# A new order for the stages behind the table lookups of a DLRM tower

## The chip, the cores and the metric

The kernel runs on one core of a Trainium2 chip. The metric is the device time of one launch in microseconds; less is better. Three timed runs of the kernel before gave 176.47, 176.49 and 176.6 us (median 176.49). The profile is one further execution.

## The reference

For each of 512 samples, 26 table rows of 128 floats are looked up and put beside the sample's dense feature, which gives 27 vectors. The 351 dot products of all pairs, between two copies of the dense feature, go through three layers.

```python
e = jnp.stack([tbl_f[ids[:, f]] for f in range(26)], axis=1)
combined = jnp.concatenate([dense[:, None, :], e], axis=1)        # 512 x 27 x 128
pairs = jnp.einsum('bnd,bmd->bnm', combined, combined)[:, I, J]   # upper triangle
h = jnp.concatenate([dense, pairs, dense], axis=1)
h = jnp.maximum(h @ W_top1 + b_top1, 0.0)                         # 607 -> 512
h = jnp.maximum(h @ W_top2 + b_top2, 0.0)                         # 512 -> 256
y = h @ W_top3                                                    # 256 -> 1
```

## The kernel before

The samples are cut into 4 tiles of 128. `columns` in SBUF holds all 27 vectors of all samples, with the 128 features on the partitions. It is filled in two ways. Nine small tables (and a tenth for tiles 2 and 3 only) are looked up by a product with a one-hot matrix: `one_hot` q (L529) is 16 matmuls, for all tiles at once. The other rows are fetched by POOL's indirect DMAs, one for each table and tile (L360), 66 in all, and `gather` t, lot (L548) transposes up to four of them on PE. Both write one of three fill banks in PSUM, and ACT or DVE copies the bank into `columns` (`fill_copy`, L367; `copier`, L173, chooses the engine by what stands before the fill in the order).

Once the columns of a tile are there, `gram` t, half (L559) does 64 dot-product blocks, which run as 128 matmuls of 27 columns. Both halves fill `gram_banks`; DVE transposes them (L499) and packs the triangle (L504). `turn` t (L582) transposes the packed pairs on PE, and ACT copies them into `pairs` (L435). `layer1` t, m (L605) is one block of 128 units: the dense product (L602) and three products with the pairs (L611); ACT or DVE adds the bias and clips in pairs of blocks. `layer2` t, half (L615) is four products, `layer3` t (L631) two. In float32, each product of these layers runs as two matmuls. The last tile differs: its second gather loads come in lots of mixed tables, ACT helps with the packing, and its blocks have banks of their own.

Every engine works through the same list, `STAGES`, which `stages()` (L113) writes out by hand. An engine takes from each stage its own share and waits at semaphores for the others, strictly in this order, so the list sets the order of the work on PE, ACT and DVE. POOL has only the gathers, tile by tile; those of tile 3 wait for `mixed_ids` (L355), which DVE makes behind its last one-hot matrix (L485). SP has the direct transfers (L332 to L347): the tables and their spread ids, each behind the buffer that it reuses, then the dense features and weights, then, after a wait for the first half Gram (L342), the pair weights of layer 1 and the weights of layer 2, and at the end the output.

Of a fill, PE waits for the bank to be copied out (L527) and for the gathered rows (L553). Of a Gram, it waits for all copies of its tile (L567) and for DVE to have turned the Gram before (L569). Layer 1 waits for ACT's copy of the pairs (L609), layer 2 for the clipped blocks (L624), layer 3 for DVE's half of layer 2 (L633).

Of the kernel before, what the change touches and what calls it, by code (L numbers as in the profile page):

```python
# [46 lines left out]
WHOLE, PARTIAL_FROM = 9, 2  # L47
# [65 lines left out]
def stages():  # L113

    def fills(t, lots):  # L120
        return [("gather", t, lot) for lot in lots if lot < len(GATHER_LOTS[t])]

    def layer1(t, *blocks):
        return [("layer1", t, m) for m in blocks]

    lots = range(max(len(lots) for lots in GATHER_LOTS))
    order = []

    early = fills(0, lots) + fills(1, lots)
    for q in range(WHOLE):  # L130
        order.append(("one_hot", q))
        if q >= 1:
            order.append(early.pop(0))
    order.append(early.pop(0))

    order += [("gram", 0, 0), ("gram", 0, 1), *early, ("one_hot", WHOLE), *fills(2, lots[:1]), ("turn", 0)]

    order += [("gram", 1, 0), *fills(2, lots[1:2]), *layer1(0, 0, 1),
              ("gram", 1, 1), *layer1(0, 2, 3), *fills(2, lots[2:3]),
              ("turn", 1), ("layer2", 0, 0), *fills(2, lots[3:]), ("layer2", 0, 1)]  # L140

    order += [("gram", 2, 0), *layer1(1, 0, 1),
              ("gram", 2, 1), *layer1(1, 2, 3), *fills(3, lots[:1]),
              ("turn", 2), ("layer2", 1, 0), *fills(3, lots[1:2]), ("layer2", 1, 1),
              *layer1(2, 0, 1), ("layer3", 0), *fills(3, lots[2:3]), ("gram", 3, 0),
              *layer1(2, 2), *fills(3, lots[3:4]), *layer1(2, 3), *fills(3, lots[4:])]

    order += [("gram", 3, 1), ("layer2", 2, 0), ("layer2", 2, 1), ("dense", 3, 0),
              ("turn", 3), ("dense", 3, 1), ("dense", 3, 2), ("layer3", 1),
              *layer1(3, 0, 1, 2, 3), ("layer2_both", 3), ("layer3", 2), ("layer3", 3)]  # L150
    return order


STAGES = stages()
FILLS = [s for s in STAGES if s[0] in ("one_hot", "gather")]

# [40 lines left out]
def dlrm_tower(nc, ids_gather, ids_one_hot, dense_t, tables, gathered_tables, w_pairs, w_dense, w2, small, out):  # L197
# [4 lines left out]
    with ExitStack() as ctx:  # L202
        def sb(name, shape, dtype=f32):
            return ctx.enter_context(nc.sbuf_tensor(name, shape, dtype))
# [4 lines left out]
        def sem(name):  # L209
            return ctx.enter_context(nc.semaphore(name))  # L210
# [9 lines left out]
        one_hot = sb("one_hot", [P, ONE_HOT_RING, CHUNKS, BATCH], f32r)  # L220
        dense = sb("dense", [P, BATCH])
        columns = sb("columns", [P, BATCH, SLOTS])
        gram = sb("gram", [P, SLOTS, QUADRANT])
# [72 lines left out]
        gram_done = sem("gram_done")  # L296
# [17 lines left out]
        @block.sync  # L314
        def _(sp):
            def load_table(q):
                table = tables[ONE_HOT[q]].rearrange("(p c) d -> p (c d)", c=CHUNKS)
                even = ROW_PARTS // 16 * 16
                dst = table_raw[:, q % RAW_RING].rearrange("p c d -> p (c d)")
                if q >= RAW_RING:  # L320
                    sp.wait_ge(lo_ready, LO_PIECES * (q - RAW_RING + 1))
                sp.dma_start(dst[0:even, :], table[0:even, :]).then_inc(table_in[q % RAW_RING], 16)
                sp.dma_start(dst[even:ROW_PARTS, :],
                             table[even:ROW_PARTS, :]).then_inc(table_in[q % RAW_RING], 16)

            def load_spread_ids(q):
                if q >= IDS_RING:
                    sp.wait_ge(shifted_ready, q - IDS_RING + 1)
                sp.dma_start(spread_ids[:, q % IDS_RING, :], ids_one_hot[q:q + 1, :].partition_broadcast(P)
                             ).then_inc(spread_ids_in[q % IDS_RING], 16)  # L330

            sp.dma_start(gather_ids[:], ids_gather).then_inc(gather_ids_in, 16)  # L332
            load_spread_ids(0)
            sp.dma_start(consts[:], small).then_inc(consts_in, 16)
            for q in range(NQ):
                load_table(q)
                if q + 1 < NQ:
                    load_spread_ids(q + 1)

            sp.dma_start(dense[:], dense_t).then_inc(dense_in, 16)  # L340
            sp.dma_start(w_dense_parts[:], w_dense).then_inc(w_dense_in, 16)
            sp.wait_ge(gram_done, 1)  # L342
            sp.dma_start(w_pairs_sb[:], w_pairs).then_inc(w_pairs_in, 16)
            sp.dma_start(w2_sb[:], w2).then_inc(w2_in, 16)
            sp.wait_ge(y_ready, 1)
            sp.dma_start(out, y[:]).then_inc(out_written, 16)
            sp.wait_ge(out_written, 16)  # L347
# [367 lines left out]
```

## Time and profile before

| what | value |
|---|---|
| median of the timed runs | 176.49 us |
| profiled execution | 173.62 us |
| its span on the core | 171.7 us |
| PE busy | 99.9 us (58%) |
| POOL busy | 64.1 us (37%) |
| DVE busy | 55.2 us (32%) |
| ACT busy | 44.6 us (26%) |
| matmuls | 1483 |
| moved by DMA | 14.48 MB, mean 84 GB/s |

The busy time of an engine counts its instructions alone; the page's second section cuts the span into 40 slices of 4.3 us and gives the busy share of each in tenths:

```profile
PE   7499920020482100029999952211496899999995
...
POOL 3777777777777773000000047777000000000000
PEclk9969995555567555556999996555559999999999
DMA  4999994125241211005663001212083000000000
```

PE has three busy stretches: at the start, from about 77 to 100 us (the one-hot products) and from about 124 us on. POOL's two stretches are the gathers of tiles 0 to 2 and those of tile 3. PEclk is the granted TensorE clock: 9 is 2.4 GHz, 5 is 1.2 GHz.

### The profile page before, as it was taken

The page shows a single profiled execution, that of the slowest core. Times are in us where ns is not written, and L with a number is a line of the kernel's source. Part 1 is how long each engine was busy: PE and PEld are TensorE (multiplying, and loading weights), DVE is VectorE, ACT ScalarE, POOL GpSimd, SP SyncE. Part 2 cuts the span into 40 slices and gives each one's busy share as a digit, 9 for nine tenths or more (in the row PEclk, how much of TensorE's full clock was granted, in tenths as well). Part 3 has the DMA queues.
Part 4 walks back from the last instruction along what each step waited for, and adds up shares of the span by engine and source line. Part 5 has one row for each costly group of instructions (what it writes and reads, how often), then busy time and mean ns, then how long its engine had stood idle before and what let it go on. Part 6 is the DMA issues. An engine that isn't in the chain of part 4 may idle for free.

```text
span 171.7 us, 3411 instructions
## 1 busy us (share of the span) xinstructions
PE 99.9 (58%) x1483; PEld 82.2 (48%) x1483; DVE 55.2 (32%) x175; ACT 44.6 (26%) x70; POOL 64.1 (37%) x70
## 2 busy tenths in 40 slices
PE   7499920020482100029999952211496899999995
PEld 2177710010360000018878841110395899998994
DVE  2479800053000000049699940000040061521410
ACT  3347000040200000095777850000003331232121
POOL 3777777777777773000000047777000000000000
PEclk9969995555567555556999996555559999999999
DMA  4999994125241211005663001212083000000000
GB/s 88 270 251 254 248 252 113 52 65 156 54 116 49 58 46 46 0 2 184 180 174 128 2 19 46 61 46 61 15 227 83 4 4 4 4 4 4 4 0 0
DMA packets 6110, 14.48 MB, mean 84 GB/s; under 512 B 1872, under 2 KB 2000, under 8 KB 6096
## 3 DMA queue, kind: packets, MB, share of 16 engines
q1 hardware_dynamic: 3984, 9.94, 22.2%
q0 software_dynamic: 2112, 4.33, 9.2%
q8 instruction: 11, 0.18, 0.4%
q14 instruction: 3, 0.02, 0.0%
HBM read 14.26 MB, written 0.00 MB: 83 GB/s over the span
## 4 chain that ended last, share of the span: by engine, by line
PE 42%; another core or an unknown queue 31%; issue 15%; DMA 4%; ACT 4%; SPq 2%; DVE 1%
PE fill_bank L542 14%; PE gram_banks L577 10%; PE layer_bank L611 5%; DMA table_raw<-tbl 4%; PE fill_bank L555 4%; PE layer_bank L626 3%; PE layer_bank L602 2%; ACT columns L424 2%; ACT table_hi L405 1%; ACT shifted_ids L397 1%; PE fill_bank L611 1%; PE gram_banks L626 1%; PE layer_bank L637 1%; PE pairs_bank L589 1%
## 5 line engine op out<-in xcount | busy, mean ns | idle before, releaser
L360 POOL DMA_INDIRECT gathered<-gathered_tables,gather_ids x50 | 48.6, 973 | 17.2 <-issue 14.9
L424 ACT COPY columns<-fill_bank 128x512 f32<-128x512 f32 (+3 forms) x27 | 21.3, 809 | 99.5 <-remote 52.6
L542 PE MATMUL fill_bank<-one_hot,table_hi 125*128 125x512 f32 (+1 forms) x80 | 35.2, 458 | 15.7 <-issue 11.3
L542 PE MATMUL fill_bank<-one_hot,table_lo 125*128 125x512 f32 (+1 forms) x80 | 32.4, 419 | 2.4 <-issue 2.4
L473 DVE TENSOR_TENSOR table_lo<-table_raw,table_hi 125x256 fp32r<-125x256 f32 x40 | 14.3, 420 | 52.8 <-ACT table_hi L405 36.4
L360 POOL DMA_INDIRECT gathered<-gathered_tables,mixed_ids x16 | 15.3, 956 | 38.8 <-DVE mixed_ids L485 34.2
L555 PE MATMUL fill_bank<-consts,gathered 128*128 128x128 f32 x66 | 11.5, 296 | 30.1 <-ACT columns L424 17.5
L577 PE MATMUL gram_banks<-columns 128*27 128x27 f32 x1024 | 17.2, 198 | 20.3 <-issue 19.4
L463 DVE TENSOR_SCALAR one_hot<-shifted_ids 125x512 fp32r<-125x512 f32 (+1 forms) x80 | 27.2, 414 | 4.5 <-issue 4.5
L542 PEld LDWEIGHTS fill_bank<-one_hot,table_hi 125*128 125x128 f32 x80 | 18.6, 234 | 20.4 <-issue 17.0
L577 PEld LDWEIGHTS gram_banks<-columns 128*27 128x27 f32 x1024 | 13.9, 110 | 24.0 <-issue 23.0
L555 PEld LDWEIGHTS fill_bank<-consts,gathered 128*128 128x128 f32 x66 | 8.5, 152 | 32.4 <-ACT columns L424 18.5
L542 PEld LDWEIGHTS fill_bank<-one_hot,table_lo 125*128 125x128 f32 x80 | 17.7, 221 | 6.3 <-issue 3.2
L499 DVE STREAM_TRANSPOSE gram<-gram_banks 128x864 f32<-128x864 f32 x4 | 4.3, 1082 | 40.2 <-PE gram_banks L577 40.2
L405 ACT CAST table_hi<-table_raw 125x1024 fp32r<-125x1024 f32 x10 | 10.8, 1085 | 2.8 <-DMA table_raw<-tbl 2.8
L611 PE MATMUL layer_bank<-pairs,w_pairs_sb 126*128 126x128 f32 x78 | 10.8, 275 | 0.0
L611 PEld LDWEIGHTS layer_bank<-pairs,w_pairs_sb 126*128 126x128 f32 x78 | 9.8, 191 | 0.0
L397 ACT ACTIVATE shifted_ids<-spread_ids,consts 125x512 f32<-125x512 int32 (+1 forms) x10 | 7.0, 699 | 5.1 <-DMA consts<-small 3.8
L626 PE MATMUL layer_bank<-hidden,w_sb 128*128 128x128 f32 x48 | 6.3, 277 | 0.0
L646 PE MATMUL pairs_bank<-warm 128*128 128x512 bf16 x13 | 5.1, 578 | 1.2 <-DVE warm L454 1.2
L626 PEld LDWEIGHTS layer_bank<-hidden,w_sb 128*128 128x128 f32 x48 | 5.7, 192 | 0.0
L602 PE MATMUL layer_bank<-dense,w_dense_sum 128*128 128x128 f32 x26 | 5.4, 290 | 0.0
(36 smaller groups left out, 43.8 us busy)
## 6 DMA issues: line engine op xcount, KB each, us to landing
table_raw<-tbl SPq DMA_DIRECT2D x10, 448.0 KB
spread_ids<-ids_one_hot SPq DMA_DIRECT2D x10, 256.0 KB
gathered<-gathered_tables,gather_ids POOLq DMA_INDIRECT x50
w_pairs_sb<-w_pairs SPq DMA_DIRECT2D x1, 756.0 KB
table_raw<-tbl SPq DMA_DIRECT2D x10, 52.0 KB
w_dense_parts<-w_dense SPq DMA_DIRECT2D x1, 512.0 KB, 5.4
w_sb<-w SPq DMA_DIRECT2D x1, 512.0 KB, 7.2
dense<-dense_t SPq DMA_DIRECT2D x1, 256.0 KB, 4.6
```

What stands on the lines that cost most here:

```text
L360: pool.indirect_dma_start(out=gathered[:, t, k, :], out_offset=None, in_=gathered_tables, in_offset=bass.IndirectOffsetOnAxis(ap=rows, axi ...
L397: nc.scalar.activation(shifted_ids[0:ROW_PARTS, q % SPLIT_RING, first:], spread_ids[0:ROW_PARTS, q % IDS_RING, first:], ACT.Identity, bias ...
L405: copy(table_hi[0:ROW_PARTS, q % SPLIT_RING], table_raw[0:ROW_PARTS, q % RAW_RING]).then_inc(hi_ready, 1)
L424: copy(*fill_copy(k)).then_inc(copied["act"], 1)
L463: nc.vector.tensor_scalar(one_hot[0:ROW_PARTS, q % ONE_HOT_RING, c, first:], shifted_ids[0:ROW_PARTS, q % SPLIT_RING, first:], float(c), N ...
L473: nc.vector.tensor_tensor(table_lo[0:ROW_PARTS, q % SPLIT_RING, chunks], table_raw[0:ROW_PARTS, q % RAW_RING, chunks], table_hi[0:ROW_PART ...
L542: last = nc.tensor.matmul(fill_bank[k % FILL_BANKS][:, 0:BATCH - first], part[0:ROW_PARTS, q % SPLIT_RING, c, :], one_hot[0:ROW_PARTS, q % ...
L555: last = nc.tensor.transpose(fill_bank[k % FILL_BANKS][:, n * TILE:(n + 1) * TILE], gathered[:, t, f, :], ident)
L577: last = nc.tensor.matmul(gram_banks[s * QUADRANT:s * QUADRANT + SLOTS, bank_half, at * SLOTS:(at + 1) * SLOTS], columns[:, n, :], columns ...
L602: nc.tensor.matmul(layer1_sums(t, m), w_dense_sum[:, m * P:(m + 1) * P], dense[:, t * TILE:(t + 1) * TILE], start=True, stop=False)
L611: last = nc.tensor.matmul(layer1_sums(t, m), w_pairs_sb[:, jj, m * P:(m + 1) * P], pairs[:, jj, :], start=False, stop=(jj == JLOW - 1))
L626: product = nc.tensor.matmul(layer2_sums(t, half), w2_sb[:, k, half * P:(half + 1) * P], hidden1[:, k, :], start=(k == 0), stop=(k == UNIT ...
```

## The change

Two edits. SP no longer waits for the first half Gram ahead of the loads of the pair weights and of layer 2's weights. And the order of the stages behind the one-hot products of the nine tables is another one:

- The first half Gram of tile 0 comes ahead of tile 1's fourth lot of gathered rows, and the one-hot product of the tenth table stands between the two halves. Tile 1's last two lots follow, then tile 1's Gram, with tile 0's turn between and around it tile 0's layer 1.
- Layer 2 of tile 0, the turn and layer 1 of tile 1 and layer 3 of tile 0 are mixed with the four lots of tile 2. Before, the first of these lots stood ahead of tile 0's turn.
- Tile 2's two half Grams follow at once, with the halves of tile 1's layer 2 behind each. Layer 3 of tile 1, the turn and layers 1 and 2 of tile 2 are mixed with tile 3's lots. Layer 3 of tiles 1 and 2 no longer stands in the last group.
- Behind tile 3's second half Gram, all three dense blocks stand ahead of its turn, and layer 2 of tile 2 has gone from there.

```diff
-    order.append(early.pop(0))
-
-    order += [("gram", 0, 0), ("gram", 0, 1), *early, ("one_hot", WHOLE), *fills(2, lots[:1]), ("turn", 0)]
-
-    order += [("gram", 1, 0), *fills(2, lots[1:2]), *layer1(0, 0, 1),
-              ("gram", 1, 1), *layer1(0, 2, 3), *fills(2, lots[2:3]),
-              ("turn", 1), ("layer2", 0, 0), *fills(2, lots[3:]), ("layer2", 0, 1)]
-
-    order += [("gram", 2, 0), *layer1(1, 0, 1),
-              ("gram", 2, 1), *layer1(1, 2, 3), *fills(3, lots[:1]),
-              ("turn", 2), ("layer2", 1, 0), *fills(3, lots[1:2]), ("layer2", 1, 1),
-              *layer1(2, 0, 1), ("layer3", 0), *fills(3, lots[2:3]), ("gram", 3, 0),
-              *layer1(2, 2), *fills(3, lots[3:4]), *layer1(2, 3), *fills(3, lots[4:])]
-
-    order += [("gram", 3, 1), ("layer2", 2, 0), ("layer2", 2, 1), ("dense", 3, 0),
-              ("turn", 3), ("dense", 3, 1), ("dense", 3, 2), ("layer3", 1),
-              *layer1(3, 0, 1, 2, 3), ("layer2_both", 3), ("layer3", 2), ("layer3", 3)]
+    order += [("gram", 0, 0), ("one_hot", WHOLE), ("gram", 0, 1), *early,
+              ("gram", 1, 0), ("turn", 0), *layer1(0, 0, 1), ("gram", 1, 1), *layer1(0, 2, 3)]
+
+    order += [("layer2", 0, 0), ("turn", 1), *fills(2, lots[:1]), ("layer2", 0, 1), *fills(2, lots[1:2]),
+              *layer1(1, 0, 1), ("layer3", 0), *fills(2, lots[2:3]), *layer1(1, 2, 3),
+              *fills(2, lots[3:]), ("gram", 2, 0), ("layer2", 1, 0), ("gram", 2, 1), ("layer2", 1, 1)]
+
+    order += [("layer3", 1), *fills(3, lots[:1]), ("turn", 2), *layer1(2, 0, 1), *fills(3, lots[1:2]),
+              *layer1(2, 2, 3), ("gram", 3, 0), ("layer2", 2, 0), *fills(3, lots[2:3]), ("layer2", 2, 1),
+              *fills(3, lots[3:4]), ("layer3", 2), *fills(3, lots[4:]), ("gram", 3, 1),
+              ("dense", 3, 0), ("dense", 3, 1), ("dense", 3, 2), ("turn", 3),
+              *layer1(3, 0, 1, 2, 3), ("layer2_both", 3), ("layer3", 3)]
...
             sp.dma_start(w_dense_parts[:], w_dense).then_inc(w_dense_in, 16)
-            sp.wait_ge(gram_done, 1)
             sp.dma_start(w_pairs_sb[:], w_pairs).then_inc(w_pairs_in, 16)
```

## Rows read from the trace of the kernel before

**Rows 1.** The waits of all engines: engine, line, waited for: us in total, times, longest us

```profile
ACT columns L424 <- remote: 52.6, 3, 27.5
```

**Rows 2.** The windows view: busy time (instructions) by engine, PEclk, DMA share, GB/s

```profile
100.00:104.00 4.00, 1.63 (x67) 1.14 (x68) 0.80 (x3) 1.19 (x3) 2.92 (x3) 1.00 0.13 37
...
116.00:120.00 4.00, 0.66 (x4) 0.18 (x3) 0.00 (x0) 0.00 (x0) 3.09 (x4) 0.50 0.23 65
...
124.00:128.00 4.00, 4.00 (x123) 3.94 (x114) 2.00 (x10) 0.41 (x1) 0.00 (x0) 0.50 0.73 201
```

**Rows 3.** The timeline of POOL (start us, us, instruction): tile 3's first and last gather

```profile
100.47 1.15 POOL L360 DMA_INDIRECT gathered<-gathered_tables,mixed_ids  x1 [34.18 <-DVE mixed_ids L485]
...
119.39 0.94 POOL L360 DMA_INDIRECT gathered<-gathered_tables,mixed_ids  x1 [0.30 <-issue]
```

**Rows 4.** The timeline of PE: start us, us, instruction, count, idle before it

```profile
100.29 0.58 PE L577 MATMUL gram_banks<-columns 128*27 128x27 f32 x46 [0.48 <-ACT columns L424]
...
123.32 1.98 PE L577 MATMUL gram_banks<-columns 128*27 128x27 f32 x147 [0.50 <-issue]
...
132.32 0.24 PE L577 MATMUL gram_banks<-columns 128*27 128x27 f32 x2 [1.50 <-issue]
...
136.52 0.36 PE L577 MATMUL gram_banks<-columns 128*27 128x27 f32 x23 [0.58 <-issue]
...
141.79 1.26 PE L577 MATMUL gram_banks<-columns 128*27 128x27 f32 x128
...
144.97 1.39 PE L577 MATMUL gram_banks<-columns 128*27 128x27 f32 x128
...
158.65 1.95 PE L577 MATMUL gram_banks<-columns 128*27 128x27 f32 x128 [0.40 <-ACT columns L424]
```

**Rows 5.** The DMA queues on the page: the one that carries instructions

```profile
q8 instruction: 11, 0.18, 0.4%
```

**Rows 6.** The timeline of SP: the load of the pair weights

```profile
123.83 0.34 SPq L343 DMA_DIRECT2D w_pairs_sb<-w_pairs  x1
```

**Rows 7.** The windows view again, during the one-hot products

```profile
92.00:96.00 4.00, 4.00 (x21) 3.34 (x20) 4.00 (x13) 2.91 (x5) 0.00 (x0) 1.00 0.01 3
```

**Rows 8.** The chain after 123 us: start us, us without overlap, PE's pieces

```profile
139.30 0.33 PE pairs_bank L589 x3
139.63 0.89 PE layer_bank L626 x8
140.53 0.44 PE fill_bank L555 x4
...
144.14 0.22 PE layer_bank L602 x2
144.37 0.67 PE layer_bank L611 x6
...
153.12 0.34 PE layer_bank L637 x4
```

**Rows 9.** The timeline of ACT: fill copies, then the copy of the pairs

```profile
125.74 0.41 ACT L424 COPY columns<-fill_bank 128x128 f32<-128x128 f32 x1 [24.55 <-PE fill_bank L555]
...
139.34 0.66 ACT L424 COPY columns<-fill_bank 128x512 f32<-128x512 f32 x1 [3.74 <-PE fill_bank L555]
139.88 0.49 ACT L435 COPY pairs<-pairs_bank 126x384 f32<-126x384 f32 x1
```

**Rows 10.** The timeline of DVE: transposition, packing, layer 1, fill copy, layer 2

```profile
136.96 1.08 DVE L499 STREAM_TRANSPOSE gram<-gram_banks 128x864 f32<-128x864 f32 x1 [9.60 <-PE gram_banks L577]
138.08 0.91 DVE L504 COPY packed<-gram 128x6 f32<-128x6 f32 x9
138.91 0.61 DVE L511 TENSOR_SCALAR hidden<-layer_bank,consts 128x128 f32<-128x128 f32 x2
141.00 0.69 DVE L495 COPY columns<-fill_bank 128x512 f32<-128x512 f32 x1 [1.49 <-PE fill_bank L555]
141.89 0.35 DVE L516 TENSOR_SCALAR hidden<-layer_bank,consts 128x128 f32<-128x128 f32 x1 [0.20 <-PE layer_bank L626]
```

## The prediction

> **What bounds the kernel now.** I read the waits first. Their longest entry is ACT's fill copy, which sat 52.6 us in three waits whose releaser the profile does not name [rows 1]. They lie in the first 74 us, while POOL issues its first 50 gathers. The change leaves every instruction of that stretch as it is, so I take it as it stands.
>
> The windows come next, for the stretch from 100 us, where the order written out in `stages()` begins to differ. From 100 to 104 PE still starts 67 matmuls, from 116 to 120 only 4, and PEclk falls to 0.50, the 1.2 GHz level; after 124 PE is busy all the time [rows 2]. POOL's last 16 gathers run from 100.47 to 120.33 [rows 3]. The timeline of PE says what starves: the Gram of tile 0, half 0, starts at 100.29, gets 46 matmuls through at once, and the last of its 128 go with the burst at 123.32 (19 of the 147 there; the other 128 are half 1) [rows 4]. So 63 matmuls of about 10 ns took 22 us, and the idle time before them is put down to "issue", not to a wait. The kernel is thus bound by PE being starved while POOL gathers, and then, from 123.32, by PE itself: its last matmul ends at 169.64, 46.3 us later. The idle gaps above 0.1 us in that stretch are 1.50, 0.58 and 0.40 us [rows 4], 2.5 us together. A reordering there can give back those 2.5 us at most, and can lose as much as it puts PE behind its own results.
>
> Two of the gaps have an odd place: inside a Gram, with nothing to wait for. I counted instructions from the first resumption, 132.32, to the second, 136.52: 2 Gram matmuls, 4 transpositions of a fill, 32 of layer 1 in matmuls and weight loads, and 105 Gram matmuls, each with its weight load, and two semaphore waits: 4 + 8 + 32 + 210 + 2 = 256. The queue that carries instructions moved 11 packets of 0.18 MB, so 16 KB each [rows 5]. I read both gaps as PE running out of instructions, one block of 256 at a time; the block between them took 4.2 us. Another block, counted on, runs from the 60th matmul of the Gram at 141.79 (142.4 us) to the 43rd of that at 144.97 (145.4), with only 0.13 us lost (1.39 against 1.26 us) [rows 4]. So a block takes at least 3.1 to 4.2 us. A half's Gram is itself 256 instructions that run in 1.2 us.
>
> The Trainium skill (Runtime: NRT & Kernel Launch, Instruction fetch mechanics) says that each engine refills its instruction memory in 16 KiB blocks of 256 instructions and that the cost of crossing a boundary is "mostly hidden". The block size agrees with the trace; "hidden" does not, at 1.50 and 0.58 us. By the page's rule the block terms below would be nothing; what that gives from rows is the first rival.
>
> **The weight loads.** Without the wait, SP issues the two loads right behind the dense weights instead of at 123.83 [rows 6]. From 92 to 96 us the DMAs move 3 GB/s [rows 7], so 1.27 MB has an idle place before the gathers start at 100.47, at the 201 GB/s of the window from 124 us [rows 2] in 6.3 us. PE first needs them after 132 us in either kernel, and SP has nothing else queued but the output. Cost 0. Bounds: the 1.50 us gap fell into their transfer, so up to 1.5 us could come back; on the other side they come just ahead of the starved stretch, and a fifth more of its 22 us would be 4.4 us. I take 0 since PE ran without a gap through the table transfers before 92 us.
>
> **The starved stretch.** Ahead of it the change only takes away 4 transpositions (tile 1's fourth lot); the first Gram waits for the copy of the last one-hot product either way, so it starts at 100.29 again, and POOL starts on the same `mixed_ids`. I let it end at 123.3 again: cost 0; the 4 transpositions come back behind it, 0.44 us [rows 8].
>
> **PE's work after it.** Summed from the chain's pieces, each stage at the duration of its like: before 43.8 us. After 43.3: the same stages plus the 0.44, less what the last layer 3 no longer carries (its half lies in an earlier gap) and less the extra 0.2 to 0.3 us that a stage takes right behind certain others. Pieces: transposing pairs 0.33, layer 2 half 0.89, fill 0.44, layer 1 block 0.22 + 0.67, layer 3 0.34 [rows 8].
>
> **PE's idle time after it**, by the new order; two ACT copies in a row end 1.0 us after the fill (0.54 to the start of the second, 0.41 for it) [rows 9], DVE has turned and packed a Gram 2.05 us after its last product, 136.9 to 138.99 [rows 10]:
> a. Gram of tile 1 right behind its last two lots: the copies, 1.0.
> b. Pairs of tile 0 turned, then layer 1 at once: ACT's 0.49 copy and 0.1 of signals less the 0.22 dense block is 0.4; here a block boundary falls too (the same stages came before, less one fill and the turn of tile 0), and 3.1 us from the last one ends 1.0 later: 1.4.
> c. Boundary at the 114th matmul of tile 1's second half: after a stalled block the next takes 4.2, of which layer 1 (1.56) and the Gram (1.07) fill 2.6: 1.6.
> d. Layer 2 of tile 0 waits in its middle for DVE, which turns, packs and then does two blocks (0.61): 0.25.
> e. Gram of tile 2 right behind its last lot, whose copy DVE makes behind two blocks of layer 1: 0.61 + 0.69 + 0.2 - 0.44 = 1.0.
> f. Boundary early in each half of tile 2's Gram: 3.1 less Gram 1.2 and layer 2 1.1: 0.9.
> g. Layer 3 of tile 1 needs layer 2's half 1 from DVE, behind the turning of tile 2: 2.05 + 0.35 + 0.1 - 1.1: 1.4.
> h. Layer 1 of tile 2: fill copy and pairs copy on ACT end 1.07 after the fill, PE has 0.55: 0.6.
> i. The last lots of tile 3: 0.1, and the 0.4 of before [rows 4].
> j. Tile 3's end. Before, layer 2 of tile 2 covered DVE; now only three dense blocks (0.67) do: 1.8 - 0.9 = 0.9, and 0.6 for the pairs' copy.
> k. Last layer 3 without tile 2's to fill the wait: 0.45.
> Sum 10.7 us. Waits on PE's queue hold everything behind them, and each of these is on PE, the path.
>
> Total: 43.3 + 10.7 - 43.8 - 2.5 = 7.7 us more. The profiled execution took 173.62 us (span 171.7 and 1.9 around it), so it would be 181.3. The three timed runs have a median of 176.49, 2.9 above; I add the difference to that: **184.2 us**. The terms with blocks (1.0, 1.6, 0.9) go from 0 to about 1 more each with a 4.2 us block; the rest from two thirds to all of it. So 180 to 187.5 for this case.
>
> **Rivals.**
> Fetching stays hidden: b, c and f lose 3.5, and 180.7 us results. For it: the 0.13 us of the block from 142.4. Against: two gaps exactly 256 instructions apart. Chance 0.20.
> The early weights feed the starved stretch. The long ACT waits of [rows 1] came in a stretch with gathers and table loads together. For it: that row; against: the loads should be through by 99. 4.4 us more: 188.6. Chance 0.11.
> Faster: the starved stretch gets shorter. What PE carries into it is less by four transpositions, and nobody names what starves it. If its end hangs on what is queued at its start and not on POOL's last gather, it shrinks; each matmul in it cost 0.36 us (22.4 / 63). It decides from 7.7 us of the 22, that is 21 matmuls; half of the stretch gives 176.49 + 7.7 - 11 = 173.2. Against: PE resumes 3 us after POOL is done, and the same stages stand in it. Chance 0.17.
> No change: the gaps fill, as PE starts weight loads ahead. The sum of all new gaps must stay under 3 us, against eleven places. 176.5, chance 0.05.
> The forecast: 0.47.
>
> About 0.2% (0.35 us) is what the measurement tells from none. Faster 0.17, same 0.05, slower 0.78. The range leaves out most of the faster case and the upper part of the worst: 176 to 188.5.
>
> **What would show it.** Right: the first Gram again from 100.3 to 123.8; the weights landed before 100; PE's last matmul near 177.3 and idle time of 10 us after 123.3; gaps of some 1.5 us inside Grams, 256 instructions apart; layer 3 of tile 1 waiting for DVE at L516; the turn of tile 3's pairs waiting for DVE and ACT. Wrong: a first Gram that is through before 120, PE's idle time after it below 5 us, or a stretch of starvation at another place, such as under the layers.

## The result

The changed kernel is slower. Its ten runs have a median of 184.59 us (183.37 to 185.94), the kernel before 176.48 us (172.7 to 177.42). The ratio is 1.0641 with a 95% interval of 1.0575 to 1.0707. The ten runs of before fall into two groups, 172.7 to 174.2 and 176.5 to 177.4, and the ratio compares with the lower one; that is why it says 6.4% while the medians stand 4.6% apart. The profiled execution took 185.26 us with a span of 183.1; before it was 173.62 and 171.7.

The page of the changed kernel, its span and its PE line of the 40 slices:

```profile
span 183.1 us, 3411 instructions
...
PE   7599900205620000399998421119777987698694
...
PEclk9969995555755555559999655555899999999969
```

The three busy stretches are there again. The last one is longer and has holes, where before it showed nines almost throughout. The waits view (engine, line, what it waited for, us in total, times, longest) puts the early stretch where it was in [rows 1]:

```profile
ACT columns L418 <- remote: 52.0, 3, 29.6
...
PE gram_banks L571 <- issue: 19.9, 23, 1.9
```

ACT's three long waits come to 52.0 us against 52.6, and PE's idle time ahead of Gram matmuls with no releaser to 19.9 against 19.4. So what changed stands behind 100 us. The timeline of PE shows it (start, us, instruction, count, idle time before it and what ended it; the line numbers are 6 below those of before):

```profile
100.77 0.58 PE L571 MATMUL gram_banks<-columns 128*27 128x27 f32 x46 [0.92 <-ACT columns L418]
...
123.85 0.48 PE L571 MATMUL gram_banks<-columns 128*27 128x27 f32 x18 [0.50 <-issue]
...
131.31 1.27 PE L571 MATMUL gram_banks<-columns 128*27 128x27 f32 x128 [0.93 <-ACT columns L418]
...
134.31 0.94 PE L605 MATMUL layer_bank<-pairs,w_pairs_sb 126*128 126x128 f32 x6 [1.02 <-ACT pairs L429]
...
138.03 0.30 PE L571 MATMUL gram_banks<-columns 128*27 128x27 f32 x14 [0.82 <-issue]
...
141.02 0.71 PE L620 MATMUL layer_bank<-hidden,w_sb 128*128 128x128 f32 x4 [0.26 <-DVE hidden L505]
...
149.59 1.26 PE L571 MATMUL gram_banks<-columns 128*27 128x27 f32 x128 [0.91 <-issue]
...
153.03 1.14 PE L571 MATMUL gram_banks<-columns 128*27 128x27 f32 x113 [0.85 <-issue]
...
156.56 0.60 PE L631 MATMUL layer_bank<-consts,hidden 128*128 128x1 f32 x4 [1.30 <-DVE hidden L510]
...
157.82 0.39 PE L596 MATMUL layer_bank<-dense,w_dense_sum 128*128 128x128 f32 x2
158.74 0.94 PE L605 MATMUL layer_bank<-pairs,w_pairs_sb 126*128 126x128 f32 x6 [0.53 <-ACT pairs L429]
159.51 0.39 PE L596 MATMUL layer_bank<-dense,w_dense_sum 128*128 128x128 f32 x2
...
168.71 1.95 PE L571 MATMUL gram_banks<-columns 128*27 128x27 f32 x128 [0.40 <-ACT columns L418]
...
172.47 0.54 PE L583 MATMUL pairs_bank<-consts,packed 128*126 128x128 f32 x3 [0.95 <-DVE packed L498]
173.58 3.85 PE L605 MATMUL fill_bank<-pairs,w_pairs_sb 126*128 126x128 f32 x18 [0.57 <-ACT pairs L429]
...
180.49 0.58 PE L631 MATMUL layer_bank<-consts,hidden 128*128 128x1 f32 x4 [0.33 <-ACT hidden L439]
```

The first Gram starts at 100.77 and gets 46 matmuls through at once, as at 100.29 in [rows 4], and its last 18 go at 123.85: the starved stretch is the same one, moved by 0.5 us. The gaps below it are new idle time, but for the 0.40 at 168.71, which [rows 4] have too. The 0.91 ahead of 149.59 has no engine's name in the view; DVE's copy of the last lot, which that Gram needs, ends just before it:

```profile
148.81 0.68 DVE L489 COPY columns<-fill_bank 128x512 f32<-128x512 f32 x1
```

From the end of that half Gram to PE's last matmul there are 56.7 us (124.33 to 181.07); before, 45.8 us (123.79 to 169.62). This stretch is what the experiments below are compared by, since the time ahead of it varies from one execution to the next: the first Gram started anywhere from 98.1 to 101.4 us in kernels with the same instructions ahead of it.

### The profile page after: what moved, and what is told of

Same layout as the page of the kernel before. It is cut to its first block, busy times and chain, and to the rows that moved or that the text cites. A ratio compares the mean times of both kernels' runs of the same rounds, so it can differ in the third digit from the quotient of the medians.

```text
span 183.1 us, 3411 instructions
## 1 busy us (share of the span) xinstructions
PE 105.1 (57%) x1483; PEld 85.1 (47%) x1483; DVE 55.7 (30%) x176; ACT 44.3 (24%) x69; POOL 64.3 (35%) x70
## 4 chain that ended last, share of the span: by engine, by line
PE 39%; another core or an unknown queue 28%; issue 16%; ACT 6%; DVE 5%; DMA 4%; SPq 2%
PE fill_bank L536 13%; PE gram_banks L571 9%; PE layer_bank L605 4%; DMA table_raw<-tbl 4%; PE fill_bank L549 4%; PE layer_bank L620 3%; ACT columns L418 2%; PE fill_bank L605 2%; DVE gram L493 2%; DVE packed L498 1%; ACT table_hi L399 1%; ACT shifted_ids L391 1%; PE layer_bank L631 1%; PE layer_bank L596 1%
## 5 line engine op out<-in xcount | busy, mean ns | idle before, releaser
L418 ACT COPY columns<-fill_bank 128x512 f32<-128x512 f32 (+3 forms) x26 | 20.8, 814 | 94.4 <-remote 52.0
L536 PE MATMUL fill_bank<-one_hot,table_hi 125*128 125x512 f32 (+1 forms) x80 | 35.1, 455 | 14.7 <-issue 10.6
L536 PE MATMUL fill_bank<-one_hot,table_lo 125*128 125x512 f32 (+1 forms) x80 | 33.6, 435 | 2.4 <-issue 2.4
L571 PE MATMUL gram_banks<-columns 128*27 128x27 f32 x1024 | 17.3, 199 | 22.1 <-issue 19.9
L536 PEld LDWEIGHTS fill_bank<-one_hot,table_lo 125*128 125x128 f32 x80 | 18.6, 232 | 6.6 <-issue 3.3
L620 PE MATMUL layer_bank<-hidden,w_sb 128*128 128x128 f32 x48 | 6.9, 283 | 0.3 <-DVE hidden L505 0.3
L640 PE MATMUL pairs_bank<-warm 128*128 128x512 bf16 x13 | 5.7, 630 | 1.2 <-DVE warm L448 1.2
```

The lines of the kernel that those rows point to most:

```text
L418: copy(*fill_copy(k)).then_inc(copied["act"], 1)
L536: last = nc.tensor.matmul(fill_bank[k % FILL_BANKS][:, 0:BATCH - first], part[0:ROW_PARTS, q % SPLIT_RING, c, :], one_hot[0:ROW_PARTS, q % ...
L571: last = nc.tensor.matmul(gram_banks[s * QUADRANT:s * QUADRANT + SLOTS, bank_half, at * SLOTS:(at + 1) * SLOTS], columns[:, n, :], columns ...
L620: product = nc.tensor.matmul(layer2_sums(t, half), w2_sb[:, k, half * P:(half + 1) * P], hidden1[:, k, :], start=(k == 0), stop=(k == UNIT ...
```

## The experiments

The theory: the order of the stages costs the time, because PE comes to stages whose inputs DVE, ACT or the instruction fetch have not delivered. The rivals: the early weight loads do it, by feeding the starved stretch; or the gaps inside Grams are traffic or a moment in time, and not blocks of instructions.

**The order alone** (`e1_order`): the changed kernel with the removed line put back.

```diff
+            sp.wait_ge(gram_done, 1)
             sp.dma_start(w_pairs_sb[:], w_pairs).then_inc(w_pairs_in, 16)
```

> The changed kernel with SP's wait for the first half Gram put back; only the order of the stages is new. If the order costs the time: as slow as the changed kernel, 8 to 11 us over the kernel before, with the same gaps (PE idle some 9 us behind 124 us), since the loads land by 132 us and layer 1 needs them only from 132 to 134 us; at most 0.5 us more. If the early loads feed the starved stretch: 3 us or more of the loss goes.

Measured: median 183.43 us, ratio 1.0633 (1.0486 to 1.078), against 1.0641 for the whole change. The gaps of the changed kernel are all there; one is larger:

```profile
132.25 0.94 PE L606 MATMUL layer_bank<-pairs,w_pairs_sb 126*128 126x128 f32 x6 [1.76 <-issue]
...
171.50 2.27 PE L606 MATMUL fill_bank<-pairs,w_pairs_sb 126*128 126x128 f32 x18 [0.57 <-ACT pairs L430]
```

The wait ahead of layer 1 of tile 0 is 1.76 us here and 1.02 with the early loads. So the order alone makes the loss. Whether the early loads give a little back there is less certain: two kernels below that load as early wait 1.38 and 0.87 us at this place, and the two ratios are the same within their intervals.

**The loads alone** (`e2_load`): the kernel before without `sp.wait_ge(gram_done, 1)`.

> The kernel before without that wait; only the loads are earlier. If the order costs the time: within 0.5 us of the kernel before; should the 1.50 us gap inside the first half of tile 1's Gram have come from the weights' transfer, it shrinks here by up to 1.5 us; if it is a block of instructions that comes late, it stays near 1.5. If the early loads cost: the starved first half Gram ends later than 123.8 by 3 us or more.

Measured: median 171.26 us against 173.46 on the same chip. Of its ten runs one took 166.44 us and the others 169.38 to 172.34; the thirteen of before took 171.68 to 176.96, so the size of the gain, 2.2 us, is rough. The first half Gram ends at 123.8, as before, so the starved stretch isn't fed. The two gaps shrink, though I had them at their size:

```profile
130.93 0.23 PE L576 MATMUL gram_banks<-columns 128*27 128x27 f32 x2 [1.06 <-issue]
...
134.85 0.36 PE L576 MATMUL gram_banks<-columns 128*27 128x27 f32 x23 [0.31 <-issue]
```

1.50 and 0.58 us of [rows 4] have become 1.06 and 0.31, 0.7 us less. They come at the same matmuls, so they are late blocks, and with the weights under way the blocks came later. Another 0.9 us of this execution is TensorE's clock: PEclk averages 0.71 over 124 to 128 us where [rows 2] have 0.50, and that is not the loads' doing as far as any run shows.

**Block boundaries moved** (`e3_shift`): the changed kernel with 32 tiny products behind the warm-up, where PE waits anyway.

```diff
+            for _ in range(32):
+                nc.tensor.matmul(pairs_bank[:, 0:16], warm[:, 0:P], warm[:, 0:16], start=True, stop=True)
```

> The changed kernel with 32 tiny extra products (16 columns, one weight load each, 64 instructions) behind PE's warm-up, where PE waits anyway. If the gaps inside Grams are blocks of 256 instructions that arrive late: they move 64 instructions, that is 32 matmuls, ahead. The gap behind the 114th matmul of tile 1's second half comes behind the 82nd, that behind the 15th of tile 2's second half falls into layer 2 or the end of the first half and shrinks to 0.5 us or less, and the 1.02 us ahead of layer 1 of tile 0 falls to 0.2 to 0.6. Time: 0.5 to 1.5 us less than the changed kernel. If they come from traffic or from a moment in time: they stay at the 114th and the 15th matmul.

```profile
134.04 1.04 PE L571 MATMUL gram_banks<-columns 128*27 128x27 f32 x101 [0.93 <-ACT columns L418]
135.38 0.40 PE L571 MATMUL gram_banks<-columns 128*27 128x27 f32 x27 [0.30 <-issue]
...
138.59 1.27 PE L571 MATMUL gram_banks<-columns 128*27 128x27 f32 x128
...
155.48 0.32 PE L571 MATMUL gram_banks<-columns 128*27 128x27 f32 x17 [0.98 <-issue]
```

The gaps moved. Tile 1's first half now breaks behind its 101st matmul (0.30 us). Its second half runs through: the boundary behind the 82nd must be there, but that block came in time, so the gap that I expected at this place is missing. In tile 2's second half the gap stands behind the 111th matmul (17 of 128 are left). That is exact too: the next boundary after the one at the 15th lies 256 instructions on, and 64 come off, 30 + 256 - 64 = 222 instructions or 111 matmuls with their loads. The gap ahead of layer 1 fell from 1.02 to 0.34. The gaps add up to 7.9 us, 1.1 less than in the changed kernel, and PE needed 54.0 us behind the first half Gram, 2.7 less (1.6 of them are a clock that fell in the changed kernel's execution, as shown further down). So in this stretch the 0.5 to 1.5 us expected are there. In the launch they are not: the median is 185.38 us, ratio 1.0646. This execution's first Gram started at 103.8, 3.0 us later; why, no run shows. The place of the gaps is settled; a saving in the whole time is not shown.

The same on the faster order (`e8_before_shift`): the kernel of `e2_load` with these 32 products.

> The kernel before without SP's wait and with the 32 tiny products behind the warm-up, which put every block boundary 64 instructions earlier. If the two gaps in tile 1's Gram are late blocks: the boundaries come behind the 94th matmul of the first half and the 73rd of the second, each asked for earlier than before, and at least one of the gaps (1.06 and 0.31 us with the early loads alone) is gone: 0.3 to 1.4 us less than with the early loads alone. If they are not, both stay where they were.

```profile
143.09 1.18 PE L576 MATMUL gram_banks<-columns 128*27 128x27 f32 x117 [0.75 <-issue]
...
146.81 0.72 PE L610 MATMUL layer_bank<-pairs,w_pairs_sb 126*128 126x128 f32 x5 [1.13 <-issue]
```

Both old gaps are gone, and two new ones stand here: behind the 11th matmul of tile 2's second half (117 of 128 are left), where the count for [rows 4] had put a boundary at the 43rd and 32 come off, and 256 instructions later inside layer 1. The time is 173.0 us against 172.23 before, ratio 1.0123 (1.0048 to 1.0199), so the 0.3 to 1.4 us expected below the early loads alone are not there: the gaps are 2.3 us together, 1.8 in `e2_load`. A boundary has to fall somewhere every 256 instructions; moved away from one Gram, it lands in the next.

**The end of the kernel before** (`e4_tail`): layer 2 and layer 3 of tile 2 back behind tile 3's last half Gram.

```diff
-              *layer1(2, 2, 3), ("gram", 3, 0), ("layer2", 2, 0), *fills(3, lots[2:3]), ("layer2", 2, 1),
-              *fills(3, lots[3:4]), ("layer3", 2), *fills(3, lots[4:]), ("gram", 3, 1),
-              ("dense", 3, 0), ("dense", 3, 1), ("dense", 3, 2), ("turn", 3),
-              *layer1(3, 0, 1, 2, 3), ("layer2_both", 3), ("layer3", 3)]
+              *layer1(2, 2, 3), ("gram", 3, 0), *fills(3, lots[2:3]),
+              *fills(3, lots[3:4]), *fills(3, lots[4:]), ("gram", 3, 1),
+              ("layer2", 2, 0), ("layer2", 2, 1), ("dense", 3, 0), ("turn", 3), ("dense", 3, 1), ("dense", 3, 2),
+              *layer1(3, 0, 1, 2, 3), ("layer2_both", 3), ("layer3", 2), ("layer3", 3)]
```

> The changed kernel with the end of the kernel before: layer 2 of tile 2 behind tile 3's last half Gram, one dense block ahead of the turn, layer 3 of tile 2 at the end. If DVE and ACT set the end of tile 3: the idle time of 0.95 ahead of the turn and 0.33 ahead of the last layer 3 is gone, that of 0.57 ahead of layer 1 falls to 0.2, and, PE being busy, its clock doesn't fall to 0.50 under tile 3's layer 1, which then takes 2.2 us and not 3.85: 3 to 4 us less than the changed kernel in all. If the clock falls for another reason, only 1.5 to 2 us are gained and the 3.85 us stay.

```profile
166.74 1.95 PE L571 MATMUL gram_banks<-columns 128*27 128x27 f32 x128 [0.88 <-ACT columns L418]
...
171.78 2.28 PE L605 MATMUL fill_bank<-pairs,w_pairs_sb 126*128 126x128 f32 x18
```

Measured: median 181.24 us, 2.2 below `e1_order` on the same chip; three of its four runs took 181.1 to 181.9 us and one 177.35. PE needs 53.0 us behind the first half Gram, 3.7 less than in the changed kernel, of which 1.6 are that clock again. No gap stands ahead of the turn or of layer 1 any more. The wait for the last lots grew from 0.40 to 0.88, since layers 2 and 3 no longer stand between them. Tile 3's layer 1 took 2.28 us and not 3.85. That part of the expectation is not shown, however: in `e1_order` it took 2.27 us behind the same gaps of 0.95 and 0.57. The clock had fallen to 0.50 in the profiled execution of the changed kernel and stayed at 1.00 there. The windows of the two (us; busy time and count of PE, PEld, DVE, ACT, POOL; PEclk; DMA share, GB/s), the changed kernel's first:

```profile
174.00:176.00 2.00, 2.00 (x12) 2.00 (x11) 0.00 (x0) 0.37 (x1) 0.00 (x0) 0.50 0.00 0
```

```profile
174.00:176.00 2.00, 2.00 (x21) 2.00 (x20) 0.52 (x2) 0.00 (x0) 0.00 (x0) 1.00 0.00 0
```

So 1.6 us of the distance between the two profiles first compared is a clock that fell in one execution, and not a part of the change that every execution pays.

**PE's waits filled** (`e7_spaced`): `e4_tail` with three stages moved.

```diff
-              *layer1(1, 0, 1), ("layer3", 0), *fills(2, lots[2:3]), *layer1(1, 2, 3),
-              *fills(2, lots[3:]), ("gram", 2, 0), ...
+              *layer1(1, 0, 1), ("layer3", 0), *fills(2, lots[2:3]), *fills(2, lots[3:]),
+              *layer1(1, 2, 3), ("gram", 2, 0), ...
-    order += [("layer3", 1), *fills(3, lots[:1]), ("turn", 2), *layer1(2, 0, 1), *fills(3, lots[1:2]),
+    order += [*fills(3, lots[:1]), ("turn", 2), *fills(3, lots[1:2]), ("layer3", 1), *layer1(2, 0, 1),
```

> The changed kernel with the end of the kernel before and three stages moved so that PE has work while DVE and ACT finish: tile 2's last lot ahead of tile 1's second pair of layer 1 blocks, tile 3's second lot behind tile 2's turn, layer 3 of tile 1 behind both. If PE's waits for results make the loss: the gaps of 0.91, 1.30 and 0.53 us and those at the end are gone and 2 to 3 us more are saved than by the end alone (which takes 3). If block boundaries or the early loads make it: less than 1 us more.

```profile
150.84 1.14 PE L571 MATMUL gram_banks<-columns 128*27 128x27 f32 x113 [0.80 <-issue]
...
154.12 0.55 PE L583 MATMUL pairs_bank<-consts,packed 128*126 128x128 f32 x3 [0.61 <-DVE packed L498]
...
162.90 1.95 PE L571 MATMUL gram_banks<-columns 128*27 128x27 f32 x128 [0.87 <-ACT columns L418]
```

Measured: median 177.78 us, ratio 1.039 (1.0308 to 1.0471). Of the 0.91, 1.30 and 0.53 us nothing is left but 0.61 ahead of the turn, which now comes while DVE still packs. Behind the first half Gram PE needs 50.6 us, 2.4 less than `e4_tail`, inside the 2 to 3 expected. Against the 45.8 of before, 4.8 us remain; the gaps that still stand (0.92, 0.87, 0.81, 0.26, 0.80, 0.61, 0.87) add up to 5.1, with 2.5 in the kernel before. The theory holds as far as it was tried: leaving the fallen clock out, filling the waits, here and in `e4_tail`, has brought back 4.5 of the 9.3 us that the order lost, and most of the waits left are those that no stage was moved into. They explain 2.6 of the 4.8 us that remain; the other 2.2 no gap shows.

**What starves the first Gram** (`e5_norows`): the kernel before without POOL's last 16 gathers. It leaves out fetching tile 3's rows and takes tile 0's in their place, so it computes something else.

> The kernel before with POOL's last 16 gathers left out; tile 3 transposes tile 0's rows instead. If PE is starved because POOL gathers: tile 0's first half Gram runs its 128 matmuls in some 1.3 us instead of 23.5, and the whole takes 21 to 22 us less. If the first Gram is slow by itself (its banks, its weights, what PE carries into it): it stays at 20 us or more.

```profile
100.90 1.46 PE L576 MATMUL gram_banks<-columns 128*27 128x27 f32 x152 [0.49 <-ACT columns L422]
104.35 1.07 PE L576 MATMUL gram_banks<-columns 128*27 128x27 f32 x104 [1.99 <-issue]
...
110.85 0.38 PE L588 MATMUL pairs_bank<-consts,packed 128*126 128x128 f32 x2 [2.70 <-issue]
...
114.68 0.29 PE L576 MATMUL gram_banks<-columns 128*27 128x27 f32 x2 [2.26 <-issue]
```

The first half Gram takes 1.2 us instead of 23.5 (its 128 matmuls and 24 of the next half stand in the row of 152). So it is POOL's gathering that starves PE. The whole took 158.14 us in its one run, against a median of 172.23 on the same chip: 14 us less and not 21 to 22. PE needs 51.7 us behind that half Gram, 5.9 more than before. Most of this went to late blocks, 1.99, 2.70 and 2.26 us, since the Grams now follow each other at full speed. Behind them the clock fell as well: PEclk is 0.50 from 115 to 119 us, and the fill and two blocks of layer 1 behind 114.68 took 4.7 us with the end of the Gram, where they took 2.5 before. The weights, which SP starts at the end of that half Gram, are under way beside the fetches. That they alone make these stalls so long is not shown, as the next experiment has two over 2 us without them.

**The gathers in one go** (`e6_early_ids`): `e2_load` with the mixed ids made behind DVE's first one-hot matrix.

> The kernel before without SP's wait, and with DVE making the mixed ids behind its first one-hot matrix, so that POOL's 66 gathers run in one go to about 87 us. If starvation follows the gathers and ends some us behind them: ACT's long waits last to 93 to 95 us instead of 73, the first Gram takes 1.3 us, and the two cancel: 0 to 4 us less than the kernel before. If what is late in the first stretch has another cause than the gathers: ACT resumes near 73 us as before, and 15 us or more are gained.

```profile
61.23 1.17 ACT L423 COPY columns<-fill_bank 128x512 f32<-128x512 f32 x1 [30.97 <-remote]
...
95.58 1.17 ACT L423 COPY columns<-fill_bank 128x512 f32<-128x512 f32 x1 [21.19 <-remote]
```

ACT's long waits last to 95.6 us, 8 us behind the end of POOL's last gather at 87.3, as the first theory had it; the first Gram takes 1.2 us; the ratio is 0.9935 (0.9837 to 1.0033). The 20 us only moved. Here, too, the Grams run at full speed and meet late blocks, with the weights already in place (the DMAs move 4 GB/s from 120 to 124 and from 127 to 131 us):

```profile
123.18 1.07 PE L576 MATMUL gram_banks<-columns 128*27 128x27 f32 x104 [2.15 <-issue]
...
130.49 0.24 PE L576 MATMUL gram_banks<-columns 128*27 128x27 f32 x2 [2.11 <-issue]
```

**The gathers beside the last one-hot products** (`e9_ids_after7`, `e9_ids_after6`, `e9_ids_after5`, `e9_ids_after6_wait`): `e2_load` with the mixed ids made behind the matrix of table 7, 6 or 5, and once with SP's wait.

```diff
                 make_one_hot(q)
+                if q == 5:
+                    dve.wait_ge(gather_ids_in, 16)
+                    nc.vector.tensor_tensor(mixed_ids[:], gather_ids[:, ID_COLUMNS - 2 * MIXED:ID_COLUMNS],
+                                            gather_ids[:, ID_COLUMNS:], ALU.add).then_inc(mixed_ids_ready, 1)
...
```

The same wait and sum go from behind the loop (cut here).

> The kernel before without SP's wait, and with the mixed ids made behind DVE's eighth one-hot matrix, some 93 us in, so that tile 3's gathers start 7 us earlier and run beside the last one-hot products. In the first stretch semaphores came late only some 12 us after POOL's start. If that holds again, the starved stretch ends with the gathers, 7 us earlier, and 6 to 8 us are gained over the early loads alone. If semaphores come late at once, the last products are held up by as much: 0 to 2 us.

> The same behind the seventh matrix, some 89 us in: gathers 11 us earlier. If late semaphores begin 12 us behind POOL's start: 9 to 12 us gained over the early loads alone. If they begin at once: 0 to 3 us, with ACT waits of 5 us and more between 90 and 105 us.

> The same behind the sixth matrix, some 83 us in: gathers 16 us earlier. Semaphores then come late from 95 us, before the last products are copied, so some of the 16 us is lost again: 5 to 14 us gained over the early loads alone; if they come late at once: within 3 us of them.

> As behind the seventh matrix, but with SP's wait, so that no weights load beside the gathers. If the loads make the late semaphores worse: 1 to 3 us less than the same without the wait. If traffic doesn't matter: 0.5 to 1 us more, what the early loads gave alone.

| kernel | median us | ratio, interval | first gather | first half Gram |
|---|---|---|---|---|
| behind 7 | 170.82 | 0.9817 (0.9688 to 0.9947) | 92.6 | 99.4 to 105.5 |
| behind 6 | 163.09 | 0.9362 (0.9276 to 0.9448) | 90.5 | 106.3 to 114.9 |
| behind 5 | 162.28 | 0.9362 (0.9294 to 0.943) | 83.8 | 109.7 to 111.4 |
| behind 6, SP waits | 166.48 | 0.9611 (0.9521 to 0.9701) | 90.4 | 106.2 to 114.7 |

Two of them take 6.4% less than the kernel before: 10.7 and 11.5 us by the medians, so 8.5 and 9.3 more than the 2.2 of the early loads alone. The first is just short of the 9 to 12 expected, the second inside the 5 to 14. The timeline of ACT shows when what it waits for begins to come late, behind table 6 first, then behind table 5:

```profile
91.93 1.23 ACT L423 COPY columns<-fill_bank 128x512 f32<-128x512 f32 x1 [0.93 <-PE fill_bank L542]
...
105.03 1.17 ACT L423 COPY columns<-fill_bank 128x512 f32<-128x512 f32 x1 [5.19 <-remote]
```

```profile
87.23 1.23 ACT L423 COPY columns<-fill_bank 128x512 f32<-128x512 f32 x1 [0.88 <-PE fill_bank L542]
...
104.67 1.17 ACT L423 COPY columns<-fill_bank 128x512 f32<-128x512 f32 x1 [10.34 <-remote]
```

The gathers start at 90.5 and 83.8. ACT still got its products on time at 96.05 and 91.08. The next ones, which PE had through at about 100.2 and 95.0, reached it at 105.03 and 104.67. So ACT is on time 5 to 7 us into the gathers and late 10 to 11 us into them; the products in between ran at their usual pace, and most of the starved stretch now lies beside work that PE had already been given. The view calls the releaser "remote"; that it is PE's signal for the filled bank that comes late is read from the kernel and not shown. Nor is every signal late: behind table 5, PE went on with DVE's one-hot matrices until 98.9, 15 us into the gathers, within 1.2 us of DVE's last one. With SP's wait the kernel is 3.4 us slower, against the 1 to 3 us faster of one theory and the 0.5 to 1 us of the other. ACT gets its bank at 104.93 and 105.03 with and without it, so the loads make no difference there. The time goes at a late block, 3.28 us here, where the weights load from 115 to 122 us, and 1.71 where they were in place, and behind the longer one PE runs at 1.2 GHz (PEclk 0.50 from 124 to 127 us), which costs 1.5 us more. PE's timelines, without the wait first:

```profile
122.58 0.23 PE L577 MATMUL gram_banks<-columns 128*27 128x27 f32 x2 [1.71 <-issue]
```

```profile
124.02 0.29 PE L578 MATMUL gram_banks<-columns 128*27 128x27 f32 x2 [3.28 <-issue]
```

Behind table 7, what I expected failed for a reason that I don't know:

```profile
92.57 8.13 POOL L359 DMA_INDIRECT gathered<-gathered_tables,mixed_ids  x1 [25.72 <-DVE mixed_ids L483]
```

POOL's first gather took 8.13 us, and the others started only at 101.0, where they had been in `e2_load`; PE was starved in the second half Gram, until 122.3. The gain expected, 6 to 8 us over the early loads, did not come. The gather ended 0.8 us behind DVE's last instruction of that stretch (99.89), but behind table 6 gathers took 0.94 to 1.10 us beside a DVE just as busy, so that alone doesn't explain it. No run here tells why it took so long.

## Why the prediction was right, and where it was not

The sign, the place and the main mechanism were right: the time went behind the starved stretch, over half of it into PE's waits, and the median of 184.59 us stands beside the 184.2 forecast. That nearness is partly luck. The step from before to after was forecast at 7.7 us. The medians differ by 8.1, but the profiles by 11.6 and the ratio gives 11.1 (0.0641 of the 173.6 that the lower group of before takes). I started from the median of three runs that lay in before's upper group, and that hid a step too small by 3.4 us. Inside the step, idle time put too high and work put too low partly cancelled.

- **The weight loads, 0.** About right. Alone they took 2.2 us off the median, of which the gaps show 0.7; the prediction had named up to 1.5 as a bound. The stretch they were feared to feed ended where it had been.
- **The starved stretch, 0.** Right: 23.6 us against 23.5. `e5_norows` shows the cause that the prediction took, POOL's gathering.
- **PE's idle time, 10.7** (its terms add up to 10.6). It came out at 9.0. Point by point, forecast and measured: a 1.0 and 0.93; b 1.4 and 1.02; c 1.6 and 0.82; d 0.25 and 0.26; e 1.0 and 0.91; f 0.9 and 0.85; g 1.4 and 1.30; h 0.6 and 0.53; i 0.5 and 0.5; j 1.5 and 1.52; k 0.45 and 0.33. The waits for DVE and ACT are within 0.12 us. Those for blocks, b and c, were put too high: the block between these two gaps took 3.7 us (134.31 to 138.03) and not 4.2. Term b varies from profile to profile, with 1.76 in `e1_order` and 1.38 in `e4_tail`. Even so the gap in c stands behind the 114th matmul, where the count of instructions had put it. The Trainium skill (Runtime: NRT & Kernel Launch, Instruction fetch mechanics), named in the prediction, is borne out in the size of a block; "mostly hidden" isn't what the rows show, with 0.82 and 0.85 us here. By that rule alone the forecast would have been 180.7.
- **PE's work, 43.3.** This is the term that was mis-sized, and the one that failed. Counted as the prediction counts, from the last burst of the first half Gram (123.85, as 123.32 before), the stretch took 57.2 us, and 48.2 without the gaps; before, the same count gives 43.8. The prediction let it shrink by 0.5, and it grew by 4.4, so 4.9 were missing. The idle time, put 1.7 too high, hid part of that. Of the 4.9, 1.6 are the clock that fell under tile 3's layer 1 (3.85 for 2.25 us). 0.4 more are the tenth table's product, which ran wholly at 1.2 GHz (3.71 us to the start of the next stage, for 3.35), as it comes straight behind the starved stretch. The rest, some 2.9 us, I put down to restarts: a stage behind a gap loses the overlap with the one before it and takes longer itself. From the dense product at 157.82 to the next one at 159.51 there are 1.69 us; without the idle 0.53 that is 1.16, where [rows 8] have 0.22 and 0.67 for the two, so the two take 0.27 us more. The changed kernel has thirteen gaps of 0.1 us or more in this stretch and the kernel before three; ten times 0.27 would be 2.7 us. That is an estimate from rows; no run tried it by itself.
- **The rivals.** "Fetching stays hidden" falls by `e3_shift` and `e8_before_shift`: gaps moved by exactly the number of instructions put in ahead. "The early loads feed the stretch" falls by `e1_order` and `e2_load`. "The starved stretch gets shorter" did not happen, though moving the gathers, in `e9_ids_after5`, shows that much was to be had there.

## What to carry to other kernels

Order a list that several engines work through by who is late with what: between a stage that PE ends and the stage that needs the other engines' answer there must be PE work of their length (here 2.05 us behind a Gram, 1.0 behind two fills), and each gap costs its restart on top. Count instructions as well as time: where 256 of PE's instructions ran in less than 3 to 4 us here, PE waited for the next ones, and a shift only moved the wait. And look at what an engine does to others that don't wait for it: starting POOL's last gathers 17 us earlier, beside few and long matmuls instead of many short ones, gave 6.4% together with the earlier loads.

## What the runs showed of the hardware that I had not expected

- While POOL issues indirect gathers, PE's many short matmuls are held up (63 in 22 us), and ACT's copies of finished banks come late (the longest wait of each trace is 22.6 to 38.0 us). Without the gathers the same Gram took 1.2 us. The short matmuls are held up within 1 us of the first gather (100.47, and from 101.05 on PE gets 5 or so each 0.75 us); ACT was on time for 7 us and late after 10. PE resumed 3.0 us behind the last gather in the kernel before, ACT 8.3 us behind it in `e6_early_ids`, and in `e9_ids_after5` ACT had its bank back as the last gather ended. What path the two share, no run tells.
- Where two stalls follow each other, a block of 256 PE instructions took 3.7 to 4.2 us from one to the next, and once, in `e5_norows` with the weights under way, 6.5 us (104.35 to 110.85). With a Gram in nearly every block, single stalls reached 2.1 us with no load beside them (`e6_early_ids`), and 2.70 and 3.28 us around the loading of the weights.
- The granted clock fell to 1.2 GHz behind gaps of 0.95 and 0.57 us in one execution and stayed at 2.4 GHz behind the same gaps in another.
- A gather that POOL began at 92.57 us held it for 8.13 us, where all others took 0.9 to 1.2. This stays open.
